# One tile of each message chunk as a rounded part and a rest in float32r, the rest made by an accumulating DMA

### What does this kernel compute?

```python
x1 = x_nodes[src].reshape(-1, 16, 32)
x2 = x_edges.reshape(-1, 16, 32)
contrib = path_coeffs[None, :, None] * x1[:, i1, :] * x2[:, i2, :]
edge_out = jnp.zeros((x2.shape[0], 16, 32), x_nodes.dtype).at[:, i3, :].add(contrib)
out = jnp.zeros((n_nodes, 512), x_nodes.dtype).at[dst].add(edge_out.reshape(-1, 512))
x = _layernorm(x + out)
```

### What does the change do?

Tile 0 of each chunk leaves the float32 matmuls. ScalarE writes minus the tile, rounded to float32r, into `REST`, and the tile, rounded, into `HI`; GpSimd issues a DMA that adds the float32 tile to `REST`, so that it holds what rounding took away. TensorE does the other seven tiles first, then waits for both parts and multiplies each by the one-hot rows in float32r. `HI` and `REST` are single buffers, so rounding a chunk waits until the chunk before is finished. The closing matmul comes after the parts. One-hot rows of the next group are made in four pieces, one per chunk, instead of at the group's first chunk, and the gathers are spread over the chunks behind the accumulating DMAs.

```diff
+    HI = at("HI", [P, CW], F32R, ring + KB16 + G // 2 * P * 2 + 2 * G * 4)
+    REST = at("REST", [P, CW], F32R, behind + KB16)
...
-        gather(1, 1)
-        with pool.Fori(1, NG // 2) as turn:
+        def rows_of(g, half, tiles):
+            if 0 in tiles:
+                pool.wait_ge(products_ready, (g + 1) * NC)
+                pool.sem_inc(waited_p, 1)
+                nc.gpsimd.tensor_copy(IDX[0:EP, half, :], keep["src"][:, bass.ds(g * G, G)]).then_inc(idx_ready, 1)
+                pool.wait_ge(idx_ready, g + 1)
+                pool.sem_inc(waited_p, 1)
+            for j in tiles:
+                nc.gpsimd.indirect_dma_start(out=X1[half][0:EP, j, :], out_offset=None, in_=dram["x_mid"],
+                                             in_offset=bass.IndirectOffsetOnAxis(ap=IDX[0:EP, half, j:j + 1], axis=0)).then_inc(x1_loaded[half], 16)
+        def low(g, c):
+            pool.wait_ge(negative_ready, g * NC + c + 1)
+            pool.sem_inc(waited_p, 1)
+            nc.gpsimd.dma_start(out=REST[0:EP, :], in_=PR[c % 2][0:EP, 0, :], accum_op=ALU.add).then_inc(low_ready[c % 2], 16)
+        def group(g, half, following=True, second=True):
+            for c in range(NC):
+                low(g, c)
+                if c < 2 and following:
+                    rows_of(g + 1, 1 - half, range(2 + 3 * c, 5 + 3 * c))
+                if c == NC - 1 and second:
+                    rows_of(g + 2, half, range(2))
+        rows_of(1, 1, range(2))
+        with pool.Fori(0, NG // 2 - 1) as turn:
             for half in range(2):
-                gather(turn * 2 + half, half)
+                group(turn * 2 + half, half)
+        group(NG - 2, 0, second=False)
+        group(NG - 1, 1, following=False, second=False)
...
-        def onehot(g, w, slot, which):
-            for part in range(2):
-                at = act.snap(made, min_val=0, max_val=2 * PAIRS)
-                tiles = slice(part * (G // 2), (part + 1) * (G // 2))
-                for j in range(G // 2):
-                    ins = nc.scalar.activation(SQ[0:EP, j, :], iota_w[0:EP, bass.ds(w * P, P)], ACT.Square, bias=negdst[0:EP, bass.ds(g * G + tiles.start + j, 1)])
-                ins.then_inc(squares, 1)
-                act.wait_ge(squares, at + 1)
-                act.sem_inc(waited_a, 1)
-                last = nc.scalar.activation(S[0:EP, slot, which, tiles, :], SQ[0:EP, :, :], ACT.Relu, bias=1.0, scale=-1.0)
-                last.then_inc(squares_read, 1)
-                act.wait_ge(squares_read, at + 1)
-                act.sem_inc(waited_a, 1)
-                act.reg_add(made, made, 1)
-        def group_onehots(g, slot):
+        def onehot(g, w, slot, which, part):
+            at = act.snap(made, min_val=0, max_val=2 * PAIRS)
+            tiles = slice(part * (G // 2), (part + 1) * (G // 2))
+            for j in range(G // 2):
+                ins = nc.scalar.activation(SQ[0:EP, j, :], iota_w[0:EP, bass.ds(w * P, P)], ACT.Square, bias=negdst[0:EP, bass.ds(g * G + tiles.start + j, 1)])
+            ins.then_inc(squares, 1)
+            act.wait_ge(squares, at + 1)
+            act.sem_inc(waited_a, 1)
+            last = nc.scalar.activation(S[0:EP, slot, which, tiles, :].bitcast(F32R), SQ[0:EP, :, :], ACT.Relu, bias=1.0, scale=-1.0)
+            last.then_inc(squares_read, 1)
+            act.wait_ge(squares_read, at + 1)
+            act.sem_inc(waited_a, 1)
+            act.reg_add(made, made, 1)
+        def group_onehots(g, slot, c):
             lo, hi = bounds(act, span[slot])
-            with act.If(hi - lo > 1):
-                with act.If(hi - lo < 3):
-                    onehot(g, second_of(span[slot]), slot, 1)
-                act.reg_add(made, made, 0)
-            onehot(g, lo, slot, 0)
-            act.sem_inc(first_ready, 1)
+            if c < 2:
+                onehot(g, lo, slot, 0, c)
+            else:
+                with act.If(hi - lo > 1):
+                    with act.If(hi - lo < 3):
+                        onehot(g, second_of(span[slot]), slot, 1, c - 2)
+                    act.reg_add(made, made, 0)
+            if c == 3:
+                act.sem_inc(first_ready, 1)
+        def rounded(g, c):
+            act.wait_ge(products_ready, (g + 2) * NC + c + 1)
+            act.sem_inc(waited_a, 1)
+            act.wait_ge(chunk_done, g * NC + c + 2)
+            act.sem_inc(waited_a, 1)
+            nc.scalar.mul(REST[0:EP, :], PR[c % 2][0:EP, 0, :], -1.0).then_inc(negative_ready, 1)
+            nc.scalar.copy(HI[0:EP, :], PR[c % 2][0:EP, 0, :]).then_inc(high_ready, 1)
...
+                rounded(g, c)
...
                 if half == 0:
                     if c == 0:
                         windows_of(act, span[1], g + 1)
-                        group_onehots(g + 1, 1)
                     else:
                         seed(c - 1, 1)
+                    group_onehots(g + 1, 1, c)
                 else:
                     with act.If(turn < NG // 2 - 1):
+                        act.reg_add(ahead_g, turn * 2, 2)
+                        following = act.snap(ahead_g, True, min_val=2, max_val=NG - 2)
                         if c == 0:
-                            act.reg_add(ahead_g, turn * 2, 2)
-                            following = act.snap(ahead_g, True, min_val=2, max_val=NG - 2)
                             windows_of(act, span[0], following)
-                            group_onehots(following, 0)
                         else:
                             seed(c - 1, 0)
+                        group_onehots(following, 0, c)
                         act.sem_inc(waited_a, 1)
                 extra_windows(g, c, half)
...
-            for tiles in (range(G // 2, G), range(G // 2 - 1, -1, -1)):
-                with pe.If(here % 2 ** (G // 2) > 0 if 0 in tiles else here >= 2 ** (G // 2)):
+            for tiles in (range(G // 2, G), range(G // 2 - 1, 0, -1)):
+                with pe.If(here % 2 ** (G // 2) > 1 if 1 in tiles else here >= 2 ** (G // 2)):
                     for j in tiles:
                         with pe.If(here % 2 ** (j + 1) >= 2 ** j):
-                            onehot = S[0:EP, half, which, j, :]
-                            nc.tensor.matmul(bank, onehot, PR[c % 2][0:EP, j, :], start=False, stop=True, skip_group_check=True)
+                            nc.tensor.matmul(bank, S[0:EP, half, which, j, :], PR[c % 2][0:EP, j, :], start=False, stop=True, skip_group_check=True)
+        def parts(c, bank, half, which, flags):
+            here = pe.snap(flags, min_val=0, max_val=2 ** G - 1)
+            with pe.If(here % 2 > 0):
+                for part in (HI, REST):
+                    nc.tensor.matmul(bank, S[0:EP, half, which, 0, :].bitcast(F32R), part[0:EP, :], start=False, stop=True, skip_group_check=True)
+        def closed(bank):
             return nc.tensor.matmul(bank[:, 0:1], zero16[0:EP, :], zrow16[0:EP, 0:1], start=False, stop=True, skip_group_check=True)
+        def rest_ready(g, c):
+            pe.wait_ge(high_ready, g * NC + c + 1)
+            pe.sem_inc(waited_t, 1)
+            pe.wait_ge(low_ready[c % 2], g * (NC // 2 * 16) + (c // 2 + 1) * 16)
+            pe.sem_inc(waited_t, 1)
         def sums(g, half, turn):
             lo, hi = bounds(pe, span[half])
@@ -1391,10 +1458,20 @@
                             pe.load([other], bits[0:1, bass.ds(g, 1), bass.ds(w, 1)].rearrange("p a k -> p (a k)"))
                             pe.wait_ge(extra_ready, pe.snap(extras, min_val=0, max_val=PAIRS) + 1)
                             pe.sem_inc(waited_t, 1)
-                            window(g, c, other_bank[:, c, :], half, 1, other).then_inc(extra_ps, 1)
+                            window(g, c, other_bank[:, c, :], half, 1, other)
+                            rest_ready(g, c)
+                            parts(c, other_bank[:, c, :], half, 1, other)
+                            closed(other_bank[:, c, :]).then_inc(extra_ps, 1)
                             pe.reg_add(extras, extras, 1)
                     pe.reg_add(extras, extras, 0)
-                window(g, c, first_bank[:, c, :], half, 0, flags[half][0]).then_inc(chunk_done, 1)
+                window(g, c, first_bank[:, c, :], half, 0, flags[half][0])
+                rest_ready(g, c)
+                with pe.If(hi - lo > 1):
+                    with pe.If(hi - lo < 3):
+                        parts(c, other_bank[:, c, :], half, 1, flags[half][1])
+                    pe.reg_add(extras, extras, 0)
+                parts(c, first_bank[:, c, :], half, 0, flags[half][0])
+                closed(first_bank[:, c, :]).then_inc(chunk_done, 1)
```

More of the change, by code:

```diff
@@ L1017, in messages_stage @@
     products_ready = sem("products_ready")
+    high_ready, negative_ready, low_ready = sem("high_readyb"), sem("negative_ready"), [sem(f"low_readyb{i}") for i in range(2)]
     seeded, chunk_done, stored, cleared = sem("seeded"), sem("chunk_done"), sem("stored"), sem("cleared")
@@ L1258, in scalar_program @@
```

(6 more changed lines are left out.)

### Where does the old version spend its time?

The page is one execution under the profiler, slowest core; times in us unless marked ns, Lnnn a source line. Parts: engine busy times, 40 slices in busy tenths (PEclk is TensorE's granted clock), DMA queues, the critical chain, the costliest instruction groups (busy, mean ns, idle before and its releaser), DMA issues. The chain is left out here.

```text
span 1540.9 us, 26918 instructions
## 1 busy us (share of the span) xinstructions
PE 1433.7 (93%) x6104; PEld 795.5 (52%) x6115; DVE 933.2 (61%) x2457; ACT 508.4 (33%) x1039; POOL 431.7 (28%) x332
## 2 busy tenths in 40 slices
PE   7999899999999899999999469999999999999980
PEld 6989785444444466666566234444444444444430
DVE  7988724001110365566667567877777767667788
ACT  3011120000000355556556412324333534544411
POOL 0000003200000133332322356455365445533300
PEclk7999999999999999999999789999999999999995
DMA  4000234032121434433444245445445444543501
GB/s 143 0 0 0 78 130 152 35 122 73 71 88 38 155 107 123 126 127 116 123 140 133 71 138 161 146 141 159 133 136 147 139 117 144 152 129 111 173 1 67
DMA packets 96799, 167.28 MB, mean 109 GB/s; under 512 B 36399, under 2 KB 36650, under 8 KB 96686
## 3 DMA queue, kind: packets, MB, share of 16 engines
q1 hardware_dynamic: 50989, 90.27, 17.3%
q0 software_dynamic: 45696, 75.84, 17.2%
HBM read 139.83 MB, written 26.07 MB: 108 GB/s over the span
## 5 line engine op out<-in xcount | busy, mean ns | idle before, releaser
L1376 PE MATMUL ps<-PR,S 125*128 125x512 f32 x1352 | 598.1, 603 | 34.9 <-issue 30.9
L1376 PEld LDWEIGHTS ps<-PR,S 125*128 125x128 f32 x1352 | 249.5, 191 | 344.4 <-issue 344.4
L1080 POOL DMA_INDIRECT X<-x_mid,IDX x160 | 293.3, 1833 | 60.8 <-issue 42.7
L1118 DVE TENSOR_TENSOR PR<-X,X 125x256 f32 x640 | 218.2, 422 | 86.1 <-PE ps L1377 76.3
L1118 DVE TENSOR_TENSOR PR<-X,shared_kept 125x256 f32 x640 | 219.6, 422 | 78.6 <-PE ps L1377 76.9
L662 DVE TENSOR_TENSOR RL<-H,RH 128x512 fp32r<-128x512 f32 x240 | 156.9, 685 | 101.6 <-ACT RH L398 84.1
L922 PE MATMUL ps<-W,shared_kept 128*128 x384 | 177.8, 596 | 1.1 <-ACT shared_kept L417 1.1
L655 DVE TENSOR_TENSOR AG<-ps,BB 128x512 f32<-128x512 f32 x40 | 27.6, 691 | 235.4 <-PE ps L872 235.1
L872 PE MATMUL ps<-W,shared_kept 128*128 128x512 f32 x320 | 142.5, 599 | 0.4 <-DVE AG L655 0.4
L872 PE MATMUL ps<-W,XT 128*128 128x512 f32 x320 | 140.6, 593 | 0.0
L791 PE MATMUL ps<-W 125*128 125x128 bf16 x1960 | 122.6, 221 | 0.0
(11 more groups left out here) (196 smaller groups left out, 1292.8 us busy)
## 6 DMA issues: line engine op xcount, KB each, us to landing
shared_kept<-in_edge_attr SPq DMA_DIRECT2D x10, 2000.0 KB
X<-in_edge_attr SPq DMA_DIRECT2D x9, 2000.0 KB
hidden<-H SPq DMA_DIRECT2D x40, 256.0 KB, 2.0
W<-in_Wl SPq DMA_DIRECT2D x8, 1024.0 KB, 5.8
W<-in_Wr SPq DMA_DIRECT2D x8, 1024.0 KB, 8.5
BB<-in_bl SPq DMA_DIRECT2D x28, 256.0 KB, 4.3
counts<-X SPq DMA_DIRECT2D x10, 640.0 KB, 3.0
X<-x_mid,IDX POOLq DMA_INDIRECT x160, 7.3
```

What stands on the lines that cost most here:

```text
L1080: nc.gpsimd.indirect_dma_start(out=X1[half][0:EP, j, :], out_offset=None, in_=dram["x_mid"], in_offset=bass.IndirectOffsetOnAxis(ap=IDX[0: ...
L1118: ins = nc.vector.tensor_tensor(PR[c % 2][0:EP, :, j * EXT:(j + 1) * EXT], X1[half][0:EP, :, bass.ds(off[j], EXT)], X2[half][0:EP, :, bass ...
L1376: nc.tensor.matmul(bank, onehot, PR[c % 2][0:EP, j, :], start=False, stop=True, skip_group_check=True)
```

### How long did it take before?

| what | value |
|---|---|
| median of 3 runs (lowest to highest) | 1545.31 us (1541.1 to 1549.48) |
| profiled execution: time, span | 1542.67 us, 1540.9 us |
| mean granted TensorE clock | 0.966 of full speed |
| busy over the span: TensorE, VectorE, ScalarE, GpSimd | 1433.7, 933.2, 508.4, 431.7 us |
| share of the chain that ended last: the message matmuls (L1376) | 38% |

### What was expected?

TensorE's float32 matmuls, busy 598.1 us, were taken to set the message stage's pace. Waits of 46 us lost against 34 us won gave 12 us more, 1556 us, in a range of 1513 to 1620 us.

### Faster or slower?

Slower: a run takes 11.6% more time than it did.

| | before | after |
|---|---|---|
| median (lowest to highest) | 1544.86 us (1541.1 to 1549.48) | 1724.53 us (1721.52 to 1727.47) |
| ratio, 95% interval | | 1.1161 (1.1124 to 1.1199) |
| profiled execution: time, span | 1542.67, 1540.9 us | 1721.52, 1719.8 us |
| mean granted TensorE clock | 0.966 | 0.933 |

What follows compares the result with a forecast made beforehand.

Steps and rivals of the forecast that it cites:

- The gain, 34 us: Message stage on TensorE: one float32 product fewer, two float32r matmuls more per chunk, saving 0.42 us each, 34 us over 80.
- the matmuls' price: TensorE in each chunk: a 0.885 us float32 product is replaced by two float32r matmuls whose starts lie 0.23 us apart.
- The prediction's best case: Accumulating DMA lands in 3.9 us, rest there at 4.8 us, nothing waits: about 1513 us; chance of any faster result 0.39.
- The landing, 6.1 us from issue: GpSimd's accumulating DMA into the rest: estimated at 6.1 us from gathers landing 3.9 to 7.3 us after issue.
- The hand-overs, 0.3 us: Chain from ScalarE's negative through GpSimd's DMA: 0.3 us allowed in all, with the rest there 7.0 us after chunk start.
- the rest's arrival: Each chunk's end: rest there 7.0 us after the chunk's start, against 6.2 us covered by seven products, 7.1 by eight.
- the wait alone, 46 us: TensorE at chunk ends: 0.8 us on 44 one-window chunks, 35 us, plus 0.3 us on 36 others, 11 us.
- One-hot rows and gathers keep up: Message stage: gathers behind accumulating DMAs, and one-hots made in pieces, should just keep up; no time was added.

### Why was the prediction wrong, point by point?

The prediction was 1556 us, slightly slower, in a range of 1513 to 1620 us. The measured 1724.5 us lie outside it: right in direction, and far too small.

**Main cause.** TensorE waits at the end of most chunks (it stood idle before the parts in 46 of 80) for the accumulating DMA to land, and that wait, with what follows it, costs about 160 us of the 180. With an accumulating DMA of the same size issued at the same place, but from constant rows to DRAM and waited for by nobody during the stage, the kernel took 1564.9 us against 1724.5. Into SBUF such a DMA ran only with GpSimd waiting for each landing, which held the gathers back (1654 to 1695 us), so what the destination does to the 160 us stays open. With the landings shortened by smaller edge loads, and the wait left as it was, the kernel took 1636 us. Three more prices come from ratios to the kernel before, times 1545 us. Leaving the DMA out altogether took off another 24 us (1.0127 to 0.9973), and VectorE's wait for gathered rows fell with it from 70.7 to 22.5 us. Leaving out ScalarE's roundings, for which TensorE and the gathers waited, took off 19 us more (0.9973 to 0.9852). What is left then is a gain of 23 us. The change would have gained that if nothing had to be waited for.

**Where the wait shows.** The traces of the change and of the change without its DMA differ by 188 us in span; three differences on TensorE make 160 us of them: idle time before the parts, 81.1 against 1.8 us; idle time before a chunk's first products, 89.3 against 52.9 us; and busy time of the same 1184 product records, 582.6 against 538.7 us. The last is the clock: in the change the granted clock of 100 us stretches is 0.86 to 0.93, so a part of each runs at 1.2 GHz, and without the DMA it is 0.98 to 1.00 for most of the stage. By the granted clock of the two traces, products ran for 106 us at 1.2 GHz in the change and for 18 us without the DMA; half of the difference is the 44 us. The Trainium skill, "TensorE: Matmul & The Clock Gate", section "HAM oscillation — how this bites in real kernels", describes matmuls that are cut up by waits for DMAs and fall back to half the clock; this trace agrees, with 44 us more busy time for the same products.

**The gain, 34 us: the matmuls' price was right.** The prediction took one float32 product of 0.885 us for two float32r matmuls 0.23 us apart. Without the DMA, where nothing held a chunk up, a one-window chunk took 6.60 us against 6.98 before, and one with two windows 7.46 against 7.95; over 44 and 36 chunks that is 34 us. The prediction's best case, about 1513 us (1545 less 34 is 1511), kept the whole gain, but even with the DMA left out the kernel took 1537.6 us. Only 23 us were left when neither the DMA nor the roundings were there to wait for; TensorE's idle time before products was then 11 us longer than before, from a cause that stays open.

**The landing, 6.1 us from issue: right in the median, wrong as a sum.** The accumulating DMA landed in 6.2 us in the median, but that was partly luck: only 9 of the 80 landings lay between 5.3 and 6.9 us, with 33 below and 38 above. Waits do not average: a landing that comes early gives TensorE nothing back, a late one costs in full. In the last chunk of a group and the first of the next, whose landings run beside the 2 MB edge load, the medians were 7.5 and 7.2 us; in the two chunks between, 4.2 and 4.7 us. With the edge loads of all but the first two groups cut to an eighth the median fell to 4.2 us. The Trainium skill, "DMA: Bandwidth & Descriptors", section "SWDGE vs HWDGE vs iDMA", says that GpSimd's DMAs and SyncE's enter different queues of the same DMA engines, which take them in turn; the shorter landings with smaller edge loads agree with that.

**The hand-overs, 0.3 us: mis-sized, and the step that failed first.** Hand-overs are the times in which a result passes from one engine or DMA to the next. In one chunk of the change, beside the 0.64 us of ScalarE's negative, the trace shows 0.12 us from the closing to ScalarE, 0.60 us from ScalarE to the DMA's start on GpSimd, and 0.73 us from the landing to the first part's matmul: about 1.45 us. With the landing of 6.06 us and the two parts that makes 8.9 us from one closing to the next, against 6.98 us before. The prediction put 7.0 us on the rest's arrival; it was usable at about 8.2 us after the closing.

**What follows a wait: left out.** The sum counted the wait alone, 46 us. The trace has 81.1 us there, 52 us in the one-window chunks against 35 put on them and 29 us against 11 in the others, then an idle start of the next chunk, of 0.9 to 1.4 us in 26 chunks, and then the half clock. Those two, 36 and 44 us, are as much again as the wait. The idle starts go with the wait: after the 12 chunks whose landing came 2 us or more before the parts began, TensorE stood idle 0.05 us at most; after the 41 where it came within 1 us, 0.87 us in the median. What TensorE does in them stays open: the profile names no releaser for 85.2 of the 89.3 us.

**One-hot rows and gathers keep up: half right.** In the change the profile puts no wait of TensorE down to ScalarE's one-hot rows, and VectorE waited for gathered rows only once, 8.1 us before its first chunk. With the DMA to DRAM that nobody waits for, when chunks are shorter, the gathers do not keep up: VectorE then waits 70.7 us for gathered rows, against 22.5 us without the DMA.

### What carries over to other kernels?

Before work is taken off the limiting engine by a side path through other engines, follow that path from the event that lets it start to the matmul that uses its result, hand-overs included, and compare its longest usual length, not its median, with the work that covers it: here a landing of 6.1 us made it 8.2 us and one of 7.5 us makes it 9.6, against 6.3 us of cover for a gain of 0.4 us. A result that comes too late can cost more than the lateness: here TensorE also started its next chunk late and ran part of it at half the clock. A side path that cannot start before the chunk ahead is finished is a new serial chain, however idle its engines are.

### What did the runs show of the hardware that was not expected?

- The accumulating DMA of 250 KB in SBUF landed in 3.9 us at best, 6.2 us in the median and 8.6 us at most. The Trainium skill, "DMA: Bandwidth & Descriptors", section "Anatomy of one DMA — SWDGE (gpsimd) path", fits a DMA from GpSimd with about 2.0 us plus the bytes at 436 GB/s, from which 2.6 us is estimated for 250 KB; the measurement decides, and every landing here took longer, counted from the start of GpSimd's issuing instruction, which lasts about 1 us. At 3.9 us it was as quick as the quickest gather of the kernel before.
- After a wait at a chunk's end TensorE began the next chunk about 1 us late (1.21 us in one chunk, 0.87 us in the median of 41), with no releaser in the profile; after the 12 chunks whose DMA had landed 2 us or more before the parts it stood idle 0.05 us at most.
- The same product records took 582.6 us busy in the change and 532.6 us with no waits at all: 50 us. By the granted clock, products ran for 106 us at 1.2 GHz in the change and for 6 us with no waits; half of that difference is the 50 us.
